# Third graph layer: count tiles turned by transposing loads instead of on TensorE

**Trace summary.** One profiled execution on the slowest core, in us unless ns is written; L12 is line 12 of the kernel. 1 busy time (PEld: TensorE's weight loads), 2 busy tenths in 40 slices (PEclk: granted clock), 3 DMA queues, 4 the chain that ended last, 5 costly groups with the idle time before them and its releaser, 6 DMA issues. The chain is left out here.

```text
span 4249.4 us, 64951 instructions
## 1 busy us (share of the span) xinstructions
PE 3459.4 (81%) x16068; PEld 2260.3 (53%) x16069; DVE 2464.6 (58%) x7800; ACT 1056.3 (25%) x2559; POOL 2133.2 (50%) x1867
## 2 busy tenths in 40 slices
PE   6367777877877777668989898989697888888878
PEld 4245555555555555455555555555454655555544
DVE  8756777777777777683121312131544666666668
ACT  0121222221222222133130303030344422222222
POOL 0366788887778888502535353530000355555520
PEclk9877777777777777788999999999798999999999
DMA  6258555555555555404534353433032333333320
GB/s 257 45 134 286 137 132 139 135 137 130 139 132 137 134 138 136 96 9 136 167 104 153 113 166 102 163 99 123 4 124 77 90 100 101 100 101 99 100 60 21
DMA packets 490706, 505.18 MB, mean 119 GB/s; under 512 B 225327, under 2 KB 395789, under 8 KB 490523
## 3 DMA queue, kind: packets, MB, share of 16 engines
q0 software_dynamic: 141664, 236.21, 22.3%
q1 hardware_dynamic: 336238, 248.00, 20.1%
q10 hardware_dynamic: 12749, 20.33, 1.3%
HBM read 433.87 MB, written 70.48 MB: 119 GB/s over the span
## 5 line engine op out<-in xcount | busy, mean ns | idle before, releaser
L1039 PE MATMUL p_out<-rows,hot 128*128 128x266 f32 x2048 | 818.4, 554 | 33.3 <-DVE rows L1161 24.3
L964 POOL DMA_INDIRECT count_dram<-number,place x384 | 655.2, 1706 | 161.8 <-issue 116.8
L1573 POOL DMA_INDIRECT rec_dram<-records,edge_place x416 | 407.2, 979 | 516.1 <-PE p_hi L1615 231.4
L1039 PEld LDWEIGHTS p_out<-rows,hot 128*128 128x128 f32 x2048 | 516.7, 272 | 227.5 <-DVE rows L1161 100.1
L956 POOL DMA_INDIRECT rows<-att_dram,idx x512 | 547.8, 1070 | 165.3 <-issue 143.8
L2103 POOL DMA_INDIRECT col_rows<-col_dram,m_idx x440 | 417.6, 949 | 368.0 <-PE p_sum L2146 201.9
L1502 PE MATMUL p_lo<-cbuf,parts 128*128 128x400 f16 x1750 | 583.9, 334 | 3.0 <-issue 3.0
L1503 PE MATMUL p_hi<-cbuf,parts 128*128 128x400 f16 x1750 | 583.6, 333 | 2.2 <-issue 2.1
L1531 DVE TENSOR_TENSOR node_sum<-p_hi,low_sb 128x400 f32<-128x400 f32 x80 | 45.9, 574 | 658.8 <-ACT low_sb L1522 564.9
L1161 DVE TENSOR_TENSOR rows<-rows 128x512 f32<-128x512 f32 x512 | 349.6, 683 | 0.2 <-ACT rows L930 0.2
L1022 PE MATMUL p_top<-rhs,hot 128*128 128x17 f32 x1024 | 182.2, 314 | 171.9 <-DVE rhs L1100 160.4
(11 more groups left out here) (394 smaller groups left out, 6193.0 us busy)
## 6 DMA issues: line engine op xcount, KB each, us to landing
cbuf<-count_dram SPq DMA_DIRECT2D x40, 2500.0 KB
dl_rep<-dl_dram SPq DMA_DIRECT2D x128, 256.0 KB
count_dram<-zeros SPq DMA_DIRECT2D x20, 1000.0 KB, 21.0
g_rows<-count_dram SPq DMA_DIRECT2D x25, 800.0 KB
rec_dram<-blank ACTq DMA_DIRECT2D x1, 17600.0 KB
records<-in_edges POOLq DMA_DIRECT2D x32, 520.0 KB
key_rep<-key_dram SPq DMA_DIRECT2D x64, 256.0 KB
m_attrs<-rec_dram SPq DMA_DIRECT2D x110, 128.0 KB
```

What stands on the lines that cost most here:

```text
L964: nc.gpsimd.indirect_dma_start(count_dram, bass.IndirectOffsetOnAxis(ap=place[r][:, n, c:c + 1].bitcast(U32), axis=0), number[r][:, 2 * n ...
L1039: m = nc.tensor.matmul(p_out[q][:, side, 0:HALF], hot[k][:, u, :], rows[k][:, u, side * HALF:(side + 1) * HALF], start=(u == 0), stop=(u = ...
L1573: nc.gpsimd.indirect_dma_start(rec_dram, bass.IndirectOffsetOnAxis(ap=edge_place[:, at:at + 1].bitcast(U32), axis=0), records[b % 3][:, j, ...
```

**Starting point.**

| | us |
|---|---|
| median of 3 runs (4154.24 to 4165.85) | 4157.53 |
| span of the profiled execution | 4249.4 |
| block that makes h, about | 3042 to 3084 |
| first product of the convolution starts | 3092.7 |
| last product of the convolution starts | 3262.3 |

**Task.**

```python
def _L2_gnn_ref(x, edge_index, W, b):
    row = edge_index[0]
    col = edge_index[1]
    h = x @ W + b
    agg = jax.ops.segment_sum(h[col], row, num_segments=n)
    deg = jax.ops.segment_sum(jnp.ones((edge_index.shape[1],), dtype=h.dtype), row, num_segments=n)
    inv_deg = jnp.where(deg > 0, 1.0 / jnp.where(deg > 0, deg, 1.0), 0.0)
    return agg * inv_deg[:, None]
...
h = jnp.maximum(_layernorm(x, axis=-1), 0.0)
x = x + _L2_gnn_ref(h, edge_index, L2_gnn_W, L2_gnn_b)
```

**Change tried.** The turned tiles no longer come from PE and DVE. `dma_start_transpose` reads the same 128 rows of the count matrix from DRAM a second time and writes them turned to SBUF, into one of four buffers; PE waits for that load alone. The plain load stays, for ACT's sums. The first two plain and the first four transposing loads are issued in the block that makes h; after that the load of tile t+4 waits for the products of tile t. The PSUM tiles and the semaphores between PE and DVE go.

```diff
-            rowsT = [sb(f"g_rowsT{q}", [P, NT, P], F16, ctx) for q in range(2)]
+            rowsT = [sb(f"g_rowsT{q}", [P, NT, P], F16, ctx) for q in range(4)]
...
-            p_block = [ps(f"g_p_block{v}", [P, 5, P], F16, ctx) for v in range(2)]
...
+            rowsT_in = [sem(f"g_rowsT_in{q}") for q in range(4)]
+
+            def load_rows(sp, t, q):
+                sp.dma_start(rows[q][:], by_src[bass.ds(t * P, P), :]).then_inc(rows_in[q], 16)
+
+            def load_turned(sp, t, q):
+                sp.dma_start_transpose(rowsT[q][:], by_src[bass.ds(t * P, P), :]).then_inc(rowsT_in[q], 16)
+
             with nc.Block() as block:
                 @block.sync
                 def _(sp):
                     sp.dma_start(gw[:], a["L2_W"].rearrange("(k p) d -> p k d", k=2)).then_inc(g_in, 16)
                     sp.dma_start(g_brow[:], a["L2_b"].partition_broadcast(P)).then_inc(g_in, 16)
+                    for t in range(2):
+                        load_rows(sp, t, t)
+                    for t in range(4):
+                        load_turned(sp, t, t)
...
                 @block.sync
                 def _(sp):
-                    def load(t, q, i):
-
-                        sp.wait_ge(blocks, t * 5 + 5)
-                        sp.nop().then_inc(waits_passed, 1)
+                    def load_over(t, q):
                         sp.wait_ge(counted, t + 1)
                         sp.nop().then_inc(waits_passed, 1)
-                        sp.dma_start(rows[q][:], by_src[bass.ds(t * P, P), :]).then_inc(rows_in[q], 16)
-
-                    source_tiles(sp, load)
-                    load(NT - 1, 0, 0)
+                        load_rows(sp, t, q % 2)
+                        sp.wait_ge(conv_ready, t - 3)
+                        sp.nop().then_inc(waits_passed, 1)
+                        load_turned(sp, t, q)
+
+                    for t in (2, 3):
+                        sp.wait_ge(counted, t + 1)
+                        load_rows(sp, t, t % 2)
+                    with sp.Fori(1, NT // 4) as i:
+                        for q in range(4):
+                            load_over(i * 4 + q, q)
+                    load_over(NT - 1, 0)
 
                 @block.tensor
                 def _(pe):
-                    pe.nop().then_inc(blocks, 10)
-
-                    def turn(t, q, b):
-
-                        pe.wait_ge(blocks_out, t * 5 + b + 1)
-                        for k in range(5):
-                            m = nc.tensor.transpose(p_block[(b + q) % 2][:, k, :], rows[q][:, (b * 5 + k) * P:(b * 5 + k + 1) * P], ident16[:])
-                        m.then_inc(blocks, 1)
-
-                    def convolve(q, b):
-                        for k in range(b * 5, b * 5 + 5):
-                            m = nc.tensor.matmul(p_conv[q][:].rearrange("p n d -> p (n d)"), rowsT[q][:, k, :],
+                    def work(t, q, i):
+                        pe.wait_ge(rowsT_in[q], i * 16 + 16)
+                        pe.wait_ge(x_added, t + 1)
+                        for k in range(NT):
+                            m = nc.tensor.matmul(p_conv[q % 2][:].rearrange("p n d -> p (n d)"), rowsT[q][:, k, :],
                                                  hw_parts[:, k].rearrange("p n d -> p (n d)"), start=(k == 0), stop=(k == NT - 1))
...
                 @block.vector
                 def _(dve):
-                    dve.nop().then_inc(blocks_out, 2)
...
-                    def take(t, q):
-                        for b in range(5):
-                            dve.wait_ge(blocks, t * 5 + b + 11)
-                            nc.vector.tensor_copy(rowsT[q][:, b * 5:b * 5 + 5, :], p_block[(b + q) % 2][:]).then_inc(blocks_out, 1)
```

More of the change, by code:

```diff
@@ L1757, in program @@
             applied = sem("g_applied")
-            (g_in, g_order, turned, taken, products, hw_ready, high_ready, rest_ready, low_ready, blocks, blocks_out, conv_ready, low_out,
+            (g_in, g_order, turned, taken, products, hw_ready, high_ready, rest_ready, low_ready, conv_ready, low_out,
              x_added, counted) = (sem("g_" + x) for x in (
-                 "in", "order", "turned", "taken", "products", "hw_ready", "high_ready", "rest_ready", "low_ready", "blocks", "blocks_out",
+                 "in", "order", "turned", "taken", "products", "hw_ready", "high_ready", "rest_ready", "low_ready",
                  "conv_ready", "low_out", "x_added", "counted"))
             rows_in = [sem(f"g_rows_in{q}") for q in range(2)]
+            rowsT_in = [sem(f"g_rowsT_in{q}") for q in range(4)]
[3 more added lines that the diff above has]
+                sp.dma_start_transpose(rowsT[q][:], by_src[bass.ds(t * P, P), :]).then_inc(rowsT_in[q], 16)
             with nc.Block() as block:
@@ L1826, in source_tiles @@
                 def source_tiles(engine, work):
-                    with engine.Fori(0, NT // 2) as i:
-                        for q in range(2):
-                            work(i * 2 + q, q, i)
+                    with engine.Fori(0, NT // 4) as i:
+                        for q in range(4):
+                            work(i * 4 + q, q, i)
                 @block.sync
                 def _(sp):
-                    def load(t, q, i):
-                        sp.wait_ge(blocks, t * 5 + 5)
-                        sp.nop().then_inc(waits_passed, 1)
+                    def load_over(t, q):
@@ L1856, in convolve @@
-                    def convolve(q, b):
-                        for k in range(b * 5, b * 5 + 5):
-                            m = nc.tensor.matmul(p_conv[q][:].rearrange("p n d -> p (n d)"), rowsT[q][:, k, :],
-                                                 hw_parts[:, k].rearrange("p n d -> p (n d)"), start=(k == 0), stop=(k == NT - 1))
[L1860 to L1869, removed]
-                        for b in range(5):
-                            if ahead:
-                                turn(t + 1, 1 - q, b)
-                            m = convolve(q, b)
+                    def work(t, q, i):
[3 more added lines that the diff above has]
+                            m = nc.tensor.matmul(p_conv[q % 2][:].rearrange("p n d -> p (n d)"), rowsT[q][:, k, :],
+                                                 hw_parts[:, k].rearrange("p n d -> p (n d)"), start=(k == 0), stop=(k == NT - 1))
@@ L1874, in work @@
                         m.then_inc(conv_ready, 1)
-                    pe.wait_ge(rows_in[0], 16)
-                    for b in range(5):
-                        turn(0, 0, b)
                     source_tiles(pe, work)
-                    work(NT - 1, 0, 0)
+                    work(NT - 1, 0, NT // 4)
                 @block.scalar
@@ L1884, in _, with count_row @@
                     act.nop().then_inc(counted, 2)
-                    def count_row(t, q, i):
-                        act.wait_ge(rows_in[q], i * 16 + 16)
+                    def count_row(t, q, n):
+                        act.wait_ge(rows_in[q], n * 16 + 16)
                         act.wait_ge(counted, t + 2)
@@ L1893, in low_sums @@
                         act.wait_ge(x_added, t + 1)
-                        nc.scalar.mul(low_sb[q][:], p_conv[q][:, 1, :], 1.0 / LO).then_inc(low_out, 1)
+                        nc.scalar.mul(low_sb[q % 2][:], p_conv[q % 2][:, 1, :], 1.0 / LO).then_inc(low_out, 1)
                     def work(t, q, i):
-                        count_row(t + 1, 1 - q, i + q)
+                        count_row(t + 1, (q + 1) % 2, i * 2 + (q + 1) // 2)
                         low_sums(t, q, i)
@@ L1927, in work @@
                         o.enter(t)
-                        take(t + 1, 1 - q)
-                        finish(t, q)
-                    take(0, 0)
+                        finish(t, q % 2)
                     o.begin(5)
```

**After the run.** The edit saved 1.0% of the run time.

The kernel after took 4116.69 us (median of 4 runs, 4111.21 to 4122.81) beside 4155.89 us for the kernel before (4145.56 to 4165.85): a ratio of 0.9899, 95% interval 0.9877 to 0.9921. It is faster by 39 us, 1.0%. A second series gave 4125.77 us beside 4165.12, again 39 us, ratio 0.9911 (0.9889 to 0.9933).

What follows compares the result with a forecast made beforehand. PE sets the pace; removing transposes (35 us) and start (9 us) gives a 44 us ceiling, about 4113 us, if DMA keeps up. Between 19 us and that it took 27 us saved: 4130 us, range 4105 to 4235 us.

Steps and rivals of the forecast that it cites:

- the middle price of a turned load: In the convolution loop, 5 us per turned load, 7.4 us for a tile's two loads; about 19 us saved.
- the ceiling of 44 us: Third layer's convolution: 35 us of PE transposes plus 9 us of start saved, if the DMA engines keep up.
- The sum: In the convolution loop, removing transposes, 0.28 us of each 1.36 us group, saves 125 x 0.28 = 35 us.
- as the forecast had said of DVE: In the convolution, DVE's copies leave a path that they did not limit.
- The head start: At the convolution's start, four turned tiles loaded during the preceding 42 us block save 9 us.
- the cost of a turned load: DMA engine time per turned load in the loop: 2.4 us lower bound, 8.2 us upper, 5 us middle.
- the upper bound: Turned load in the loop: 3,200 packets of 256 bytes at 41 ns, 8.2 us, together 10.6 us a tile.
- The 3.1 us: Turned load in the loop at the skill's 261 GB/s; nearly the whole 44 us would be won.
- What limits the supply: In the loop, DMA engines carry every tile twice: 2.4 us plain plus the turned load, against PE's 5.4 us.
- The way to be slower: In the loop, turned loads at 10.6 us a tile keep PE waiting: 49 us more, 4207 us; chance slower 0.38.
- break-even: In the loop's 21 tile loads, near 8.1 us a tile, that is 5.8 us for a turned load.
- The forecast's sum: Start and loop time as 21 tiles at the loads' price plus 6 us for the last, against 180 us now.

**Why the prediction was right, and too small.**

The forecast was 4130 us, 27 us saved, in a range of 4105 to 4235; the kernel took 4116.69 beside 4155.89 us, 39 us saved. The mechanism was forecast as it came: PE sets the pace, its transposes go, the start goes, and the loads nearly keep up. The 27 us were not added up but chosen between 19 us, by the middle price of a turned load, and the ceiling of 44 us, and the range of 130 us is wide, so that the time lies in it says little.

**The main cause: PE, which sets the pace of this loop, no longer spends time on transposes.** The sum took 0.28 us of every 1.36 us for them, 35 us in all, as the ceiling for the loop. The loop went from 170.5 to 140.8 and 143.7 us in two profiles, so 27 to 30 us. With the 625 transposes put back on PE, nobody reading their results and DVE copying nothing, the loop was 170.2 us again and the kernel took 4158.74 us beside 4164.98. So it was PE's time, not DVE's copies or the exchange of PSUM buffers, as the forecast had said of DVE. Where PE never ran short of turned tiles, as with the plain loads left out, the loop took 135.6 us, and the 35 us were there in full.

**The head start** was put at 9 us and measured 12. The stretch from the first normalised tile to the first product fell from 53.4 to 41.4 us. With the early loads moved back it was 53.6 us, and the kernel took 4139.87 us beside 4164.98, 14 us less gain than with them. The loop of that kernel was longer too (147.8 us), as its lead of loaded tiles was gone. Of the 12, 9 are PE's wait for the first tile and its turning. The other 3 come from the block that makes h, which ended sooner, and this was not foreseen; the last section tells of it.

**The step that was mis-sized is the cost of a turned load.** The forecast took 5 us of all sixteen DMA engines as the middle between 2.4 and 8.2 us, with 7.4 us for both loads of a tile. The count behind the upper bound, 3,200 packets of 256 bytes, was right. Their price was not: 41 ns was the mean of a queue that moves quite other packets, and with the plain loads left out the turned loads alone showed 18.2 ns, so 3.6 us a tile. The kernel after issued a pair of loads every 5.7 to 5.8 us, against PE's 5.4. Of the ceiling of 44 us, 39 to 42 us came in. The loop gave 5 to 8 us less than its 35 (140.8 and 143.7 against 135.6 us), for PE's waiting late in it and, in the first of the two profiles, 2 us of lower TensorE clock at its start; the head start gave 3 us more than its 9. So the sum of the ceiling came close in part by luck, as two errors were of opposite sign.

The Trainium skill, in "DMA: Bandwidth & Descriptors", section "Latency and other measured facts", gives 261 GB/s for one transposing kernel with a non-contiguous middle dimension, and about 350 to 400 GB/s for contiguous ones. The trace agrees with the order of size and with neither figure: 800 KB of turned tile in 3.6 us of the engines is 225 GB/s, and in stretches with nothing else in flight the queue moved at most 291 GB/s. The 3.1 us that the forecast had worked out from the first figure were nearer to 3.6 than the 5 us of its own middle.

**What limits the supply** was said to be the time of the engines, 2.4 us and the turned load added. With the measured 3.6 us that would be 6.0 us a tile, near the 5.8 us seen, but the engines did more when they were asked by two queues, so what held the kernel after was the issuing queue. A transposing load holds the issuing queue for 3.3 us when it stands alone, and for 4.9 us behind a plain load of 800 KB. With the plain loads issued by ACT, the hold was 3.7 us, the engines moved 319 GB/s in place of some 280, and the loop took 135.6 us in one profile (144.3 in another, with one load that took 15.9 us to land, cause unknown); the time, 4133.4 and 4126.53 us in two series, was no better than the kernel after. With six buffers and the turned loads issued two tiles ahead of the plain ones, the supply was as slow as in the kernel after and the loop took 137.9 us in its one profile, because the lead outlasted the lag. That kernel took 4116.04 us beside 4169.42, ratio 0.9889 against 0.9899 and 0.9911 of the kernel after, too close to call it faster.

**The way to be slower** was real. The forecast put break-even near 8.1 us a tile; its own terms (180 us for start and loop, less 6 us for the last tile, over 21 loads) give 8.3. With every turned load made twice, a tile needed 9.6 us in the mean, above it, and the kernel took 4199.98 us beside 4165.12. The forecast's sum, 21 tiles and 6 us for the last, would give 28 us more for 9.6 us a tile; the time rose by 35 us and the layer by 39. What the sum leaves out is the ends: the first load of the loop was issued 11 us after the first product, and the last sum began 18 us after the last tile's turned load was issued.

**What to carry to other kernels.**

Where PE is full and DMA a third busy, as in this loop, work can move from one to the other, and the gain is PE's time for it as long as the new supply per tile stays near PE's time per tile; a load that can start in an earlier, quiet block pays a second time. Price small-packet transfers by the packet of that kind, not by a queue's mean. When more buffers bring nothing, look at what stands ahead of the load in the order of the queue that issues it: here six buffers gave no more lead than four (loop 144.7 us) until the order was shifted (137.9 us).

**What the runs showed of the hardware.**

A transposing load is not a quick issue: `DMA_TRANSPOSE` of 128x3200 float16 occupied SyncE's queue for 3.3 us in the median with no plain loads in the loop, while a plain load of the same 800 KB took 0.33 us to issue. Behind a plain load on the same queue it took 4.9 us, and with the plain loads on another queue 3.7 us. It also cost the engines more than a plain load: 3.6 against 2.4 us of all sixteen.

The early loads slowed the start of the block that makes h and yet shortened the block. In the kernel after, PE waited 3.8 us for the bias and weights of the block in place of 2.4 us, while the new loads were in flight (DMA share of the first 6 us 0.65 against 0.24). But TensorE's granted clock was then 1.00 from 3038 us on, and in the kernel before, in the same stretch of the block (12 to 18 us after its start), 0.53. The first row is of before, the second of after (stretch, busy times, granted clock, DMA share, GB/s):

```profile
3051.40:3057.40 6.00, 4.49 (x13) 3.56 (x14) 3.09 (x9) 2.88 (x8) 0.00 (x0) 0.53 0.00 0
```
```profile
3038.00:3044.00 6.00, 4.45 (x23) 3.72 (x24) 4.90 (x14) 4.18 (x12) 0.00 (x0) 1.00 1.09 239
```

0.5 of full speed is the lower of the clock's levels, 1.2 GHz. PE got through 23 matmuls in the row of after and 13 in that of before. In the 6 us before its row PE of before had been busy 3.96 us at a mean clock of 0.75, and PE of after 5.80 us at 0.57: it had started later and found more work waiting for it. The last high part of h was begun 39.3 to 39.4 us after the block's start in all ten profiles with early turned loads, and the granted clock 12 to 18 us after the start was 1.00 in each. In the four without them (the kernel before twice, the one with the early loads moved back, and the kernel before with only its plain loads early) it was 42.0 to 42.2 us, at 0.53 to 0.56. That the denser start of PE's work kept the clock up is an explanation that fits all fourteen, but no run tested it by itself.

The start of the loop shows the same two levels in one kernel. The first row is of the first profile of the kernel after, the second of the other one, each the first 5 us of the loop:

```profile
3067.40:3072.40 5.00, 4.99 (x16) 1.96 (x17) 0.54 (x4) 4.87 (x3) 0.00 (x0) 0.66 0.22 60
```
```profile
3075.10:3080.10 5.00, 5.00 (x24) 2.27 (x25) 0.54 (x4) 4.87 (x3) 0.00 (x0) 1.00 0.22 64
```

PE is as busy in both, but ran 16 products in one and 24 in the other. So a busy time alone does not tell how much was done.
